# Softmax probabilities turned by DMA transposes of fp16 halves, in place of TensorE transposes of fp32

### What is the reference?

```python
x = x + tanh(g_xattn[0]) * L0_xattn(ctx_1024, layernorm(x))  # 8 heads of 64; keys are the normed context and the 100 latents
x = x + tanh(g_ffn[0])   * L0_ffn(layernorm(x))
x = x + tanh(g_xattn[1]) * L1_xattn(layernorm(x), ctx_1024)  # 16 heads of 64; keys are the raw context
x = x + tanh(g_ffn[1])   * L1_ffn(layernorm(x))              # 8 experts, top 2
# inside each xattn, for every head:
attn = softmax(q @ k.T)
out = attn @ v
```

### What was edited?

The turns by TensorE, the copies out of PSUM and the `turn` groups go. After the exponential, ScalarE casts the first half of a tile's probabilities to fp16 (`Phi`) and GpSimd the second half; VectorE subtracts once for the low half (`Plo`), all in the normal layout in SBUF. SyncE then issues two DMA transposes for each tile, into `PThi` and `PTlo`. The values of tile g - 3, not g - 2, are made at step g, so one more step follows the last tile. All weight loads and the second loads of the context are put between these transposes in SyncE's one queue. The copy of the turned output (Z) goes from VectorE to ScalarE. To make room, several buffers share space: the context of batch 1 lies where the split expert weights go later, and both context reloads go to one buffer.

```diff
@@ SyncE
+SP_WORK = [[] for _ in range(NT)]
+SP_WORK[2] += [("again", 0)]
+SP_WORK[9] += [("turn_rows", 2)]
+SP_WORK[11] += [("again", 1)] + [("weights", _n) for _n in range(4)]
+SP_WORK[18] += [("turn_rows", 3)]
+for _n, _g in enumerate([g for g in range(12, NT) if g not in (17, 18)][:WPIECES]):
+    if _n + 4 < WPIECES:
+        SP_WORK[_g].append(("weights", _n + 4))
...
+            def again(b):
+
+                sp.wait_ge(S["values_done"], 1 + 2 * b)
+                sp.dma_start(raw[0][:, 0:KT - 1, :], a["ctx_main"][b]).then_inc(S[f"again_{b}"], 16)
+                sp.dma_start(raw[0][:KLAST, KT - 1, :], a["ctx_tail"][b]).then_inc(S[f"again_{b}"], 16)
...
+            def weights(n):
+
+                if n >= 4:
+                    sp.wait_ge(S["w_split"], n - 3)
+                elif n == 0:
+                    sp.wait_ge(S["piece_done"], PIECE["fold", 7] + 1)
                 sp.dma_start(wstage[:, n % 4, :], a["experts"][n // 3, n % 3]).then_inc(S[f"wstage_{n % 4}"], 16)
+
+            def turn_prob(n):
+
+                h, r, kts = n % 2, ROWS_OF[n], TILES[n][0].KT
+                if n >= 2:
+                    sp.wait_ge(S["v_ready"], n - 1)
+                for rows, cols, ready, name in ((Phi, PThi, ("hi_act", "hi_pool"), "pt_hi"), (Plo, PTlo, ("lo_ready",), "pt_lo")):
+                    for s in ready:
+                        sp.wait_ge(S[s], n + 1)
+                    out = cols[:, h, 0:kts * r].rearrange("p (t q) -> p t q", q=r)
+                    sp.dma_start_transpose(out, rows[:r, h, 0:kts * P]).then_inc(S[f"{name}{h}"], 16)
+
+            loads = {f.__name__: f for f in (again, turn_rows, weights)}
+            for n in range(NT):
+                for kind, *args in SP_WORK[n]:
+                    loads[kind](*args)
+                turn_prob(n)
@@ GpSimd
+            def prob_hi(n):
+
+                h, r, cols = n % 2, ROWS_OF[n], slice(HALF, TILES[n][0].KT * P)
+                pool.wait_ge(S["exp_done"], n + 1)
+                if n >= 2:
+                    pool.wait_ge(S[f"pt_hi{h}"], 16 * (n // 2))
+                    pool.wait_ge(S["lo_ready"], n - 1)
+                g_.tensor_copy(Phi[:r, h, cols], prob[:r, h, cols]).then_inc(S["hi_pool"], 1)
+
             for g in range(NT):
+                prob_hi(g)
                 for e in events_of(g):
                     event(e)
                 for kind, *args in POOL_WORK[g]:
@@ TensorE
-            def turn_group(n, k):
-                r = ROWS_OF[n]
-                q = GROUPS_BEFORE[n] + k
-                pe.wait_ge(S["exp_done"], n + 1)
-                if q >= 2:
-                    pe.wait_ge(S["pt_lo"], q - 1)
-                for s, kt in enumerate(GROUPS_OF[n][k]):
-                    last = tr(turn[:, q % 2, s * r:(s + 1) * r], prob[:r, n % 2, kt * P:(kt + 1) * P], ident[:r, :r])
-                last.then_inc(S["turned"], 1)
-
-            def values(n, kts):
+            def values(n):
...
+                for name in ("pt_hi", "pt_lo"):
+                    pe.wait_ge(S[f"{name}{n % 2}"], 16 * (n // 2 + 1))
...
             def step(g):
...
+                if 4 <= g:
+                    piece(("Z", g - 4))
+                if 3 <= g:
+                    values(g - 3)
+                for e in MIDDLE[g] + END[g]:
                     if e[0] in PIECE_KINDS:
                         piece(e)
@@ ScalarE
+            def prob_hi(n):
+
+                h, r = n % 2, ROWS_OF[n]
+                act.wait_ge(S["exp_done"], n + 1)
+                if n >= 2:
+                    act.wait_ge(S[f"pt_hi{h}"], 16 * (n // 2))
+                    act.wait_ge(S["lo_ready"], n - 1)
+                fn(Phi[:r, h, 0:HALF], prob[:r, h, 0:HALF], ACT.Copy).then_inc(S["hi_act"], 1)
@@ VectorE
+            def prob_lo(n):
+
+                h, r, cols = n % 2, ROWS_OF[n], slice(0, TILES[n][0].KT * P)
+                dve.wait_ge(S["hi_act"], n + 1)
+                dve.wait_ge(S["hi_pool"], n + 1)
+                if n >= 2:
+                    dve.wait_ge(S[f"pt_lo{h}"], 16 * (n // 2))
+                v.tensor_tensor(Plo[:r, h, cols], prob[:r, h, cols], Phi[:r, h, cols], ALU.subtract).then_inc(S["lo_ready"], 1)
...
+                if 1 <= g <= NT:
+                    prob_lo(g - 1)
+                    rinv_of(g - 1)
                 for e in EARLY[g]:
                     event(e)
```

More of the change, by code:

```diff
@@ L66 @@
 NT = len(TILES)
-STEPS = NT + 2
+STEPS = NT + 3
 ROWS_OF = [min(P, job.heads * NQ - t * P) for job, t in TILES]
[L69 to L73, removed]
 LATENTS, PRE_FFN, PRE_L1, PRE_MOE, MOE_IN, MOE_OUT = range(6)
@@ L125 @@
 for _b, _q in ((0, (14, 15, 19)), (1, (21, 22, 23))):
-    _s = JOBS[_b].first + JOBS[_b].T + 2
+    _s = JOBS[_b].first + JOBS[_b].T + 3
     middle(_s, ("O", _b))
[L128 to L135, removed]
+    end(_s, ("stats", _b, PRE_FFN), ("apply", _b, PRE_FFN))
+    first(_s + 1, ("T", _b, PRE_FFN))
+    middle(_s + 1, ("F", _b))
+    end(_s + 1, ("tanh", _b))
+    early(_s + 2, ("ffn", _b), ("stats", _b, PRE_L1))
+    end(_s + 2, ("apply", _b, PRE_L1))
+    first(_s + 3, ("T", _b, PRE_L1))
+    middle(_s + 3, ("Q", B + _b, 0))
     for _k, _g in enumerate(_q):
         middle(_g, ("Q", B + _b, _k + 1))
-_s = JOBS[2].first + JOBS[2].T + 2
+_s = JOBS[2].first + JOBS[2].T + 3
 middle(_s, ("O", 2))
@@ L153, in events_of @@
 def events_of(g):
-    return FIRST[g] + ([("Z", g - 3)] if g >= 3 else []) + EARLY[g] + MIDDLE[g] + END[g]
+    return FIRST[g] + ([("Z", g - 4)] if g >= 4 else []) + EARLY[g] + MIDDLE[g] + END[g]
 UNITS = B * E
-TAIL = [("gu", 0), ("down", 0), ("step", NT), ("gu", 1), ("down", 1), ("step", NT + 1), ("gu", 2), ("down", 2), ("Z", NT - 1),
+TAIL = [("gu", 0), ("down", 0), ("step", NT), ("gu", 1), ("down", 1), ("step", NT + 1), ("gu", 2), ("down", 2), ("step", NT + 2), ("Z", NT - 1),
         ("gu", 3), ("O", 3), ("stats", 1, PRE_MOE), ("down", 3), ("apply", 1, PRE_MOE), ("gu", 4), ("T", 1, PRE_MOE),
@@ L204, in zcols @@
     return slice((n % 2) * C, (n % 2 + 1) * C)
+HALF = KT * P // 2
 def qcols(k):
@@ L222, in flamingo_core @@
         xqT = sb("xqT", [P, B * NQ])
-        raw = sb("raw", [P, B, KT, C])
+        space = sb("space", [P, 4 * E * 3 * FF // 4])
+        first_raw = sb("first_raw", [P, 4 * FT * NQ])
+        raw = [w[:, 0:KT * C].rearrange("p (t c) -> p t c", c=C) for w in (first_raw, space)]
         Xhi = sb("Xhi", [P, B, KT + 1, C], F16)
@@ L231, in flamingo_core @@
         prob = sb("prob", [P, 2, KW])
+        Phi = sb("Phi", [P, 2, KW], F16)
+        Plo = sb("Plo", [P, 2, KW], F16)
         PThi = sb("PThi", [P, 2, KW], F16)
@@ L272, in flamingo_core @@
         ffn_pre = sb("ffn_pre", [P, B, C])
-        hraw = sb("hraw", [P, B, C])
+        hraw = ffn_pre
         hThi = sb("hThi", [P, B * NQ], F16)
         hTlo = sb("hTlo", [P, B * NQ], F16)
-        wThi = sb("wThi", [P, E, 3, FF], F16)
-        wTlo = sb("wTlo", [P, E, 3, FF], F16)
+        halves = space[:, :].bitcast(F16).rearrange("p (h e k f) -> p h e k f", h=2, e=E, k=3)
+        wThi, wTlo = (halves[:, k, :, :, :] for k in range(2))
         UW = FT * NQ
[L279 to L282, removed]
+        ahi, alo = (w[:, 0, 0:3 * UW].rearrange("p (n w) -> p n w", n=3) for w in (QThi, QTlo))
+        sil, actf = (first_raw[:, k * 2 * UW:(k + 1) * 2 * UW].rearrange("p (n w) -> p n w", n=2) for k in range(2))
         sqs = sb("sqs", [P, 4, C], F16)
@@ L390, in plink @@
                 pool.wait_ge(S["pool_chain"], chain[0])
-            g_.memset(raw[:, :, KT - 1, :], 0.0).then_inc(S["pad_ready"], 1)
+            for w in raw:
+                last = g_.memset(w[:, KT - 1, :], 0.0)
+            last.then_inc(S["pad_ready"], 1)
             g_.memset(minus_half[:, :], -0.5)
@@ L417, in ctx_norm @@
             def ctx_norm(j):
-                rows = raw[:, j, :, :]
+                rows = raw[j]
                 pool.wait_ge(S["ctx_rstd"], len(CHUNKS) + 1)
@@ L425, in affine @@
                 wide = [w.unsqueeze(1).to_broadcast([P, hi - lo, C]) for w in (lnmw, lnmb)]
-                rows = raw[:, j, lo:hi, :]
+                rows = raw[j][:, lo:hi, :]
                 plink(g_.tensor_tensor(rows, rows, wide[0], ALU.mult))
@@ L452, in x_split @@
                 pool.wait_ge(S["v_ready"], JOBS[b].first + JOBS[b].T)
-                plink(g_.tensor_copy(Xhi[:, b, tiles, :], raw[:, b, tiles, :]))
-                last = g_.tensor_tensor(Xlo[:, b, tiles, :], raw[:, b, tiles, :], Xhi[:, b, tiles, :], ALU.subtract)
+                plink(g_.tensor_copy(Xhi[:, b, tiles, :], raw[0][:, tiles, :]))
+                last = g_.tensor_tensor(Xlo[:, b, tiles, :], raw[0][:, tiles, :], Xhi[:, b, tiles, :], ALU.subtract)
                 if k:
@@ L459, in w_split @@
                 e, k, s = n // 3, n % 3, n % 4
+                if n == 0:
+                    pool.wait_ge(S["values_done"], 2)
                 pool.wait_ge(S[f"wstage_{s}"], 16 * (n // 4 + 1))
@@ L607, in scores @@
                     last.then_inc(S["score_ready"], 1)
```

(81 more changed lines are left out.)

49 lines of the change are left out of this document (15 added, 34 removed).

### What does the profiler show before the change?

The page is one execution under the profiler, slowest core; times in us unless marked ns, Lnnn a source line. Parts: engine busy times, 40 slices in busy tenths (PEclk is TensorE's granted clock), DMA queues, the critical chain, the costliest instruction groups (busy, mean ns, idle before and its releaser), DMA issues.

```text
span 324.6 us, 8787 instructions; the slowest of 8 cores (322.6 to 324.6 us)
## 1 busy us (share of the span) xinstructions
PE 306.2 (94%) x3492; PEld 264.8 (82%) x3492; DVE 238.7 (74%) x683; ACT 191.6 (59%) x421; POOL 124.3 (38%) x158
## 2 busy tenths in 40 slices
PE   7588899889999989999999999999999999999994
PEld 6456788778889778888898988889879888999993
DVE  3679788865658976668967856574787988539995
ACT  1448656565657655655665665463657575745684
POOL 5494810723303293015699700000648071003434
PEclk9759999999999999999999999999999999999999
DMA  7981100002024230002533300000102000000000
GB/s 157 313 275 28 66 3 2 3 0 93 2 62 116 51 89 14 2 0 56 142 99 101 112 18 2 1 2 2 39 27 67 3 0 2 2 3 2 4 3 13
DMA packets 12161, 16.05 MB, mean 49 GB/s; under 512 B 7070, under 2 KB 7642, under 8 KB 11994
## 3 DMA queue, kind: packets, MB, share of 16 engines
q1 hardware_dynamic: 11690, 14.71, 16.4%
q10 hardware_dynamic: 432, 0.79, 0.9%
HBM read 13.82 MB, written 0.10 MB: 43 GB/s over the span
## 4 chain that ended last, share of the span: by engine, by line
PE 74%; DVE 13%; ACT 7%; DMA 3%; issue 2%; POOL 1%; POOLq 0%; ACTq 0%; DVEq 0%
PE turn L616 14%; PE vbank L633 8%; PE score L603 8%; PE vbank L634 7%; PE vbank L635 7%; PE score L604 7%; PE score L605 7%; PE side L568 3%; PE side L525 3%; ACT prob L834 3%; DMA raw<-in_ctx_main 3%; PE side L560 2%; DVE prob L1063 2%; PE side L548 2%; DVE raw L1150 2%
## 5 line engine op out<-in xcount | busy, mean ns | idle before, releaser
L822 ACT ACTIVATE PThi<-turn 128x512 f16<-128x512 f32 (+2 forms) x126 | 66.2, 558 | 73.5 <-PE turn L616 73.3
L1070 DVE TENSOR_TENSOR PTlo<-turn,PThi 128x512 f16<-128x512 f32 (+2 forms) x126 | 77.5, 640 | 35.4 <-ACT PThi L822 34.7
L1063 DVE TENSOR_SCALAR_CACHE_REDUCE prob<-score 128x722 f32<-128x722 f32 (+4 forms) x94 | 74.2, 809 | 20.4 <-PE score L605 19.5
L633 PE MATMUL vbank<-Xhi,PThi 128*128 128x128 f16 (+2 forms) x494 | 87.5, 219 | 0.0
L635 PE MATMUL vbank<-Xhi,PTlo 128*128 128x128 f16 (+2 forms) x494 | 87.3, 219 | 0.0
L634 PE MATMUL vbank<-Xlo,PThi 128*128 128x128 f16 (+2 forms) x494 | 87.3, 219 | 0.0
L616 PE MATMUL turn<-ident,prob 128*128 128x128 f32 (+2 forms) x494 | 67.2, 270 | 2.6 <-DVE PTlo L1070 2.0
L834 ACT ACTIVATE prob<-prob,negm 128x1444 f32<-128x1444 f32 (+4 forms) x54 | 65.0, 1206 | 0.9 <-DVE negm L1098 0.9
L616 PEld LDWEIGHTS turn<-ident,prob 128*128 128x128 f32 (+2 forms) x494 | 52.5, 140 | 5.4 <-issue 3.5
L603 PE MATMUL score<-XThi,QThi 128*128 128x361 f16 (+4 forms) x174 | 54.8, 315 | 0.6 <-DVE QTlo L992 0.6
L604 PE MATMUL score<-XTlo,QThi 128*128 128x361 f16 (+4 forms) x174 | 54.3, 312 | 0.0
(11 more groups left out here) (171 smaller groups left out, 542.9 us busy)
## 6 DMA issues: line engine op xcount, KB each, us to landing
wraw<-in_experts SPq DMA_DIRECT2D x24, 256.0 KB, 2.7
raw<-in_ctx_main SPq DMA_DIRECT2D x3, 704.0 KB
wraw<-in_folds SPq DMA_DIRECT2D x1, 2048.0 KB, 15.6
wraw<-in_folds SPq DMA_DIRECT2D x2, 512.0 KB, 9.9
rest_params<-in_rest_params SPq DMA_DIRECT2D x1, 708.0 KB, 16.5
raw<-in_ctx_main ACTq DMA_DIRECT2D x2, 256.0 KB, 6.6
wsm<-in_small SPq DMA_DIRECT2D x1, 320.0 KB, 8.8
norm_params<-in_norm_params ACTq DMA_DIRECT2D x1, 260.5 KB, 10.6
```

What stands on the lines that cost most here:

```text
L633: mm(out, ph, Xhi[:, b, kt, :], start=(kt == 0), stop=False)
L822: fn(PThi[:, n % 2, cols], turn[:, q % 2, 0:cols.stop - cols.start], ACT.Copy).then_inc(S["pt_hi"], 1)
L1063: return v.tensor_scalar(out, banks, 1.0, None, ALU.mult, ALU.max, accum_out=mx[:r, g % 2, part:part + 1])
L1070: v.tensor_tensor(PTlo[:, n % 2, cols], turn[:, q % 2, 0:cols.stop - cols.start], PThi[:, n % 2, cols], ALU.subtract).then_inc(S["pt_lo"], 1)
```

### How fast was the old version?

| what | value |
|---|---|
| median of 3 runs | 326.85 us (326.42 to 327.01) |
| the profiled execution's own time | 326.38 us |
| its span on the slowest core | 324.6 us |
| TensorE (PE) busy | 306.2 us, 94% |
| VectorE (DVE) busy | 238.7 us, 74% |
| ScalarE (ACT) busy | 191.6 us, 59% |
| GpSimd (POOL) busy | 124.3 us, 38% |
| first and last start of a score matmul | 19.9 and 273.6 us |
| granted TensorE clock, mean of the core | 0.979 |

### What happened to the run time?

The kernel now needs 1.0% more time.

The changed kernel took 330.1 us (median of 4 runs, 329.11 to 331.05) and the kernel before 326.63 us beside it: 1.0104 times as long, with a 95% interval of 1.007 to 1.0139. It is slower by 1%, where 298 us had been forecast. The profiled execution took 329.11 us, with a span of 327.2 us.

What follows compares the result with a forecast made beforehand. The prediction took TensorE to bound the attention stage, 94% busy, with DMA the narrower new path. From 326.9 us it took 45 us of turns and gave back 16 us of stalls: 298 us, range 284 to 317.

Steps and rivals of the forecast that it cites:

- the price of the waits in SyncE's queue: SyncE's queue: transposes behind waiting loads stall about 5 us at steps 9, 11 and 18, giving back 16 us of 45.
- taken to gain like all others: All 40 score steps: each falls from about 6.3 us to near 5.2, with no exception named for the first.
- TensorE loses 1.1 us of turns a step: Attention stage: TensorE's turns, 14% of the chain, leave it entirely, 1.1 us a step, 45 us in all.
- VectorE keeps up: Attention steps: one subtraction takes about 1.7 us, 68 us in all; VectorE needs about 4.2 us a step.
- the DMA engines are the narrow place: Attention stage: transposes and loads keep the DMA engines busy 223 us, against the 209 us TensorE would need.
- the 25 us of loads: DMA engines: weights and context loaded again take 25 us, the forecast's own estimate, within the 223 us.
- The rival case: Back-to-back transposes run at 7 us a pair instead of 4.6, time about 350 us; slower was given 0.08.

### Why was the prediction wrong?

**The main cause.** The probabilities' DMA transposes stood in one in-order queue behind a turn of the context that waits for GpSimd and behind 1.7 MB of loads, and while they had not landed their fp16 source buffers stayed held, so that ScalarE's casts stopped, and TensorE with them. Four steps took 38.7 us instead of 26.0. With only those other transfers moved in the queue they took 26.5 us, and the kernel 323.9 us instead of 330.1, now 0.7% faster than the kernel before. The forecast had some 16 us of stalls against a gain of 45 us. Set against a gain of 1.1 us a step, the profiles show about 46 us lost: 15.4 in the first eleven steps, 17.1 in the next four, 10.0 in the last 24, and 3.4 at the end. How much stood in the queue counts as well as the order: with the order left alone and half of the transposes left out, the four steps took 33.7 us.

**The step that failed most is the price of the waits in SyncE's queue: "about 5 us" each at steps 9, 11 and 18, put at 16 us in all.** Two of the three places were right, the size was not: 17 us were lost to two of them alone. The late transposes of tiles 9 and 11 were felt in steps 13 and 14, which took 14.3 and 13.6 us. The four steps from 11 to 15 took 12.7 us more than before, where a gain of 4.4 was due. At step 18 the queue cost little: the cast two tiles on waited 0.93 us, and step 21 took 6.2 us, against 5.3 with half of the transposes left out. Steps 18 to 22 gained nothing all the same (30.3 us, from 30.2), but TensorE's longest wait in them, 2.0 us, was for VectorE. The forecast counted how late the transposes land at TensorE. It did not count that a transpose which has not landed keeps its fp16 source buffer, so that ScalarE's cast two tiles on waits (7.63 and 4.77 us), and with it everything behind the cast in ScalarE's queue. TensorE then waited 7.0 and 5.9 us, not for the DMA but for ScalarE's and VectorE's small copies.

**The clock of TensorE had no term in the sum.** The granted clock of the slowest core fell from 0.979 to 0.916 as a mean, from 1.00 to 0.85 in the first eleven steps and from 1.00 to 0.82 in the next four. In these four, TensorE was busy 24.9 us, as before, though the turns had left it; with the other transfers moved in the queue it was busy 22.2 us, with 250 matmuls instead of 245, at 0.94. What the clock cost in the whole kernel no run separates from the gaps of TensorE ahead of it.

**The first eleven steps were taken to gain like all others; they took 81.0 us instead of 77.7, where 12 us less was due.** This was not foreseen at all. Two causes were found. The subtraction of the low half now reads two tensors from SBUF and GpSimd's long operation beside it grows from 3.44 to 4.94 us; then VectorE's addition of a single column waits 3.37 us for GpSimd, and TensorE 4.43 us for VectorE. With that addition made by a reduce, step 7 fell from 12.0 to 8.3 us and the kernel, with the queue moved as well, to 321.6 us. And a step with two side pieces (small products such as folds and queries) now needs ScalarE's copy of the first one behind the exponential (1.95 us) and the cast (0.84 us) before TensorE can go on: with one piece to a step, steps 3 and 8 fell from 9.3 and 9.6 to 6.0 and 5.7 us. The total stayed at 321.0 us all the same: other steps grew, some by waits and some, as step 7, by a lower clock (0.69 instead of 1.00). Splitting the casts otherwise (three tiles wholly on ScalarE) changed nothing, 330.2 us.

**That TensorE loses 1.1 us of turns a step was right as work, and only in part as time.** From step 15 to step 39 TensorE's busy time fell by 27.4 us (145.5 to 118.1), where 26 were due. But the 24 steps took 130.0 us, from 146.4, which is 16.4 us: TensorE's idle time grew from 0.9 to 11.9 us. Steps without a side piece fell from 5.3 to 4.1 us, steps with a fold from 6.2 to 6.6 us to 4.7 to 5.3.

**"VectorE keeps up" is the step that failed there.** The subtraction was put at 1.7 us a tile and 68 us in all, and took 1.96 us at the mean and 78.5 us. In steps 20, 32 and 34, which took 7.7, 6.0 and 6.8 us, TensorE waited 2.0, 1.8 and 2.3 us for normed rows that VectorE makes behind this subtraction; in the kernel before it waited for none of them. In step 20 the subtraction itself took 2.68 us beside GpSimd, and VectorE was busy for 7.3 of 7.7 us. And the steps with VectorE's routing work stayed at 4.9 to 5.2 us (5.3 before), since score copies of 1.76 us, low half 1.76 us and 1.1 to 1.4 us of routing follow one another on VectorE almost without a gap. That these waits make up the rest of the missing gain is read from the traces; no run took them away.

**That the DMA engines are the narrow place, 223 us of work against TensorE's 209, was nearly right as work and wrong as a limit.** From step 0 to step 39 they were busy for about 211 us of 249.7. The 40 pairs took about 183 us of all 16 engines (the queue's 72.3% of the span now, less 16.4% before), where 190 were put. That sum took the context's transposes as 1,408 columns; they have 12 blocks, 1,536 columns, by which the same readings give 4.2 and 4.6 us a pair and 173 us. For the 25 us of loads no row was named. The share was 1.04 to 1.08 in steps 15 to 30, but without half of the transposes it was 0.63 to 0.67 and these steps took 78.5 instead of 79.5 us. The whole kernel then took 316.6 us, so the second transpose of all tiles costs about 13.5 us, 5 of them in steps 11 to 15. Around the turn of the context and the first weights the rate may have its part: with the queue moved and the sums made by a reduce there are 6 us at a share of 1.21 in which TensorE worked 1.38 us, but there, too, a cast of ScalarE waited 3.11 us behind the context's turn.

**The end was left out.** From the last score maximum to the last scaled output it took 10.2 us before and 14.8 after (275.4 to 285.6 and 274.6 to 289.4 us), as cast, subtraction and two transposes follow one another with no further tile to hide them; the transpose of the second last tile alone landed 5.65 us after its issue. The stage from there to the end grew by 3.4 us. Together +3.3, +12.7, -16.4, +3.4 and -0.4 us before step 0 give +2.6 us of span (324.6 to 327.2).

**The rival case, transposes running at 7 us a pair through all steps, did not come.** The trace has pairs every 5.3 us, and issue to landing took 4.0 and 4.4 us at the median, against 3.9 and 4.2 for the context transposes before. Where two pairs were issued back to back, at 111.20 and 115.31 us, they were 4.1 us apart.

What stays open: with everything mended, 321 us still lies 23 us above the forecast. The remaining waits at steps 7, 14, 18, 20 and 31 and the lower clock were seen in the traces, but not taken away one by one.

### What carries over to other kernels?

When work moves from an engine to a DMA queue, list what is issued in that queue in order, with what each entry waits for, and follow the buffer of every late entry back to the engine that fills it: in-order engines turn one late transfer into a stop of all. Keep bulk loads and transfers with foreign waits out from in front of the transfers of the inner loop, or put them where the loop has slack. Cut the trace of before and after by the loop's steps and compare stage by stage; a total of +1% hid -16 and +19 us.

### What did the runs show of the hardware?

- VectorE and GpSimd slowed each other. Under VectorE's `tensor_tensor` with both inputs in SBUF (1.93 us), a GpSimd operation took 4.94 us, 3.44 us otherwise, and a one-column `tensor_tensor` of VectorE took 3.37 us beside it, but 0.15 us alone; the `tensor_reduce` in its place never took more than 0.149 us. The low-half subtraction of before, with one input in PSUM, ran beside GpSimd in 0.69 us. By the Trainium skill, SBUF — State Buffer, section "Who interferes with whom", a VectorE instruction with two SBUF inputs contends with GpSimd's reads, one with a single SBUF input does not (outside the modes that use two ports), and `tensor_reduce` on trn2 never does. The trace agrees: 3.37 us with two SBUF inputs, 0.69 us with one, at most 0.149 us for the reduce.
- Back-to-back transposes of fp16 in SBUF ran with 201 GB/s at a DMA share of 1.09 (the changed kernel from 112 to 116 us, where only transposes had been issued). The Trainium skill, DMA: Bandwidth & Descriptors, section "Latency and other measured facts", has an effective 261 GB/s for DMA transposes with a non-contiguous middle dimension, and more for contiguous ones. Here it was less, 201 GB/s, and the measurement decides.
- A DMA share above 1.0 over 80 us went with a TensorE that was busy 94% of it. The share alone does not say that a kernel waits for DMA.
